# Zeros ahead of TensorE's pauses, another order of the first transfers, and early loads for the last stage

## The edit

A new helper multiplies a tile of zeros by itself into a result buffer, with `start` on the first round only; the convolution that follows then adds to those zeros (`begin=False`). It stands before the first waits of the first convolutions of stage A, before the last two of its fourth convolution, and at the beginning of stage B. VectorE now writes the zeros tile, first of all. The seam tile of unit 0 is loaded from the input in place of a copy from the row tile, and its upper part is cleared by memset in place of a transfer of zeros. The first transfers stand in another order, with the first convolution's weights by themselves, and several waits are on finer semaphores. In stage Q the tile `raw` now shares its memory with `left`, and the sync queue loads `left` for the first four units there; stage B no longer does.

```diff
+def start_from_zero(pe, zeros, ps, rounds):
+    for n in range(rounds):
+        for a in range(2):
+            for c in range(4):
+                pe.matmul(ps[32 * c:32 * c + 32, a, :], zeros[64 * a:64 * a + 64, 0, 0:PAIR],
+                          zeros[64 * a:64 * a + 64, 0, :], start=n == 0, stop=False)
-def conv(pe, begun, weights, ks, ps, first, second):
+def conv(pe, begun, weights, ks, ps, first, second, begin=True):
...
-                                 start=kw == 0, stop=kw == 2)
+                                 start=begin and kw == 0, stop=kw == 2)
 # stage A, sync queue
-            sp.dma_start(weights[:, 0:N_CONV, ...]).then_inc(params_in, 16)
-            sp.dma_start(bias ...), sp.dma_start(mask ...)
-            for n in range(3):
-                load_halves(sp, n, (1,))
+            sp.dma_start(weights[:, 0:1, ...]).then_inc(first_weights_in, 16)
+            load_halves(sp, 0, (1,))
+            sp.dma_start(weights[:, 1:N_CONV, ...]).then_inc(params_in, 16)
+            load_halves(sp, 1, (1,))
+            load_halves(sp, 2, (0, 1))
 # stage A, gpsimd
-            pool.memset(zeros[:, :, :], 0.0).then_inc(ready, 1)
+            pool.memset(x_seam[:, :, :, OFF - 1:OFF + W + 1:W + 1], 0.0).then_inc(ready, 1)
+            for u in range(2):
+                for v in range(2):
+                    pool.dma_start(x_seam[64 * u:64 * u + 32, 0, v, MIDDLE], pair_rows(x, 0, u, v, 0)) \
+                        .then_inc(x_seamed[0], 16)
...
-                    if at + p < n_units:
+                    if 0 < at + p < n_units:
...
-            for q in (32, 96):
-                pool.dma_start(x_seam[q:q + 32, 0, :, MIDDLE], zeros[q:q + 32, :, :]).then_inc(x_seamed[0], 16)
 # stage A, tensor
+            pe.wait_ge(zeros_ready, 1)
+            start_from_zero(pe, zeros, ps[0], 4)
             pe.wait_ge(ready, N_READY)
+            pe.wait_ge(first_weights_in, 16)
+            pe.wait_ge(x_in[0], 128)
...
+                if at == 1:
+                    start_from_zero(pe, zeros, ps[3], 3)
...
-                        pe.wait_ge(h_seamed[1], 2 * n + 4)
                         if j >= 1:
                             pe.wait_ge(o_ready, n)
+                        if j >= n_units - 3:
+                            start_from_zero(pe, zeros, ps[3], 3)
+                        pe.wait_ge(h_seamed[1], 2 * n + 4)
...
+                        if j == 0:
+                            start_from_zero(pe, zeros, ps[1], 3)
+                            pe.wait_ge(params_in, 48)
 # stage A, scalar
-            for n in range(3):
-                load_halves(act, n, (0,))
+            load_halves(act, 0, (0,))
+            act.dma_start(bias ...), act.dma_start(mask ...)
+            load_halves(act, 1, (0,))
 # stage A, vector
+            v.memset(zeros[:, :, :], 0.0).then_inc(zeros_ready, 1)
+            for u in range(2):
+                v.memset(x_seam[64 * u + 32:64 * u + 64, 0, :, MIDDLE], 0.0).then_inc(ready, 1)
 # stage Q, sync queue, after the loop over chunks and ahead of the last stores
+            sp.wait_ge(d_ready, NCH)
+            for n in range(LEFT_AHEAD):
+                sp.dma_start(left[:, n, :, MIDDLE], x2[n:n + 1, :, :, :]).then_inc(left_in, 16)
 # stage B
-            for n in range(4):
-                load(n, n)
+            start_from_zero(pe, zeros, ps[0][0], 6)
             pe.wait_ge(ready, N_READY)
```

More of the change, by code:

```diff
@@ L37 @@
 N_CONV = 6
+LEFT_AHEAD = 4
 def run_steps(eng, step, groups, n_steps, unroll):
@@ L133, in build_phase_a @@
         ps = [ctx.enter_context(nc.psum_tensor(f"ps{k}", [128, 2, W], F32)) for k in range(4)]
+        first_weights_in = sem("first_weights_in")
         params_in = sem("params_in")
+        params_ready = sem("params_ready")
+        zeros_ready = sem("zeros_ready")
         links_in = sem("links_in")
@@ L159, in build_phase_a @@
         block = ctx.enter_context(nc.Block())
-        N_READY = 15
+        N_READY = 12
         def steps(eng, step):
@@ L175, in _ @@
         def _(sp):
-            sp.dma_start(weights[:, 0:N_CONV, :, :, :], weights_d[:, 0:N_CONV, :, :, :]).then_inc(params_in, 16)
-            sp.dma_start(bias[:, 0:N_CONV], bias_d).then_inc(params_in, 16)
-            sp.dma_start(mask[:, :], mask_d).then_inc(params_in, 16)
             def load(n, at):
@@ L186, in load @@
                     sp.wait_ge(y_ready, n - XR + 1)
+                if at == n_units - 1:
+                    sp.wait_ge(zeros_ready, 1)
                 for u in range(2):
@@ L204, in store_difference @@
                     sp.dma_start(dd[bass.ds(n, 1), :, :], dw[0:QUAD, at % XR, 0, :]).then_inc(d_stored[at % XR], 16)
-            for n in range(3):
-                load_halves(sp, n, (1,))
+            sp.dma_start(weights[:, 0:1, :, :, :], weights_d[:, 0:1, :, :, :]).then_inc(first_weights_in, 16)
+            load_halves(sp, 0, (1,))
+            sp.dma_start(weights[:, 1:N_CONV, :, :, :], weights_d[:, 1:N_CONV, :, :, :]).then_inc(params_in, 16)
+            load_halves(sp, 1, (1,))
+            load_halves(sp, 2, (0, 1))
             sp.dma_start(weights[:, N_CONV:2 * N_CONV, :, :, :], weights_d[:, N_CONV:2 * N_CONV, :, :, :]) \
@@ L233, in _ @@
                 pool.memset(t[:, :, :, OFF - 1:OFF + W + 1:W + 1], 0.0).then_inc(ready, 1)
-            pool.memset(x_seam[:, :, :, OFF - 1:OFF + W + 1:W + 1], 0.0).then_inc(ready, 1)
             pool.memset(ident[:, :], 0.0).then_inc(ident_ready, 1)
             pool.memset(ones[:, :], 1.0).then_inc(ident_ready, 1)
-            pool.wait_ge(ready, N_READY)
             def difference(n, at, rounds):
@@ L263, in input_seam @@
                                          x_rows[q:q + 32, at % XR, :, MIDDLE]).then_inc(x_seamed[(at + p) % XR], 16)
-            for q in (32, 96):
-                pool.dma_start(x_seam[q:q + 32, 0, :, MIDDLE], zeros[q:q + 32, :, :]).then_inc(x_seamed[0], 16)
             for n in range(2):
                 input_seam(n, n, 1)
+            pool.wait_ge(ready, N_READY)
             pool.wait_ge(ident_ready, 2)
@@ L292, in step @@
                         pe.wait_ge(h_ready[0], 2 * s)
-                    conv(pe, begun, weights, entries(0, at, n_units), ps[0], x_seam[:, slot, :, :], x_rows[:, slot, :, :]) \
+                    conv(pe, begun, weights, entries(0, at, n_units), ps[0], x_seam[:, slot, :, :], x_rows[:, slot, :, :],
+                         at > 0) \
                         .then_inc(conv_done[0], 1)
@@ L297, in step @@
                     if j < n_units - 1:
-                        pe.wait_ge(h_seamed[1], 2 * n + 4)
                         if j >= 1:
                             pe.wait_ge(o_ready, n)
+                        if j >= n_units - 3:
+                            start_from_zero(pe, zeros, ps[3], 3)
+                        pe.wait_ge(h_seamed[1], 2 * n + 4)
                         conv(pe, begun, weights, entries(3, j, n_units), ps[3], h_rows[1][:, j % 2, :, :],
-                             h_seam[1][:, (j + 1) % 2, :, :]).then_inc(conv_done[3], 1)
+                             h_seam[1][:, (j + 1) % 2, :, :], 0 < j < n_units - 3).then_inc(conv_done[3], 1)
                 if at >= 2 and at - 2 < n_units:
@@ L316, in step @@
                         conv(pe, begun, weights, entries(1, j, n_units), ps[1], h_rows[0][:, j % 2, :, :],
-                             h_seam[0][:, (j + 1) % 2, :, :]).then_inc(conv_done[1], 1)
+                             h_seam[0][:, (j + 1) % 2, :, :], j > 0).then_inc(conv_done[1], 1)
             steps(pe, step)
@@ L325, in _ @@
         def _(act):
-            for n in range(3):
-                load_halves(act, n, (0,))
+            load_halves(act, 0, (0,))
+            act.dma_start(bias[:, 0:N_CONV], bias_d).then_inc(params_in, 16)
+            act.dma_start(mask[:, :], mask_d).then_inc(params_in, 16)
+            load_halves(act, 1, (0,))
+            act.wait_ge(zeros_ready, 1)
+            nc.scalar.activation(bias[:, N_CONV:N_CONV + 1], zeros[:, 0, 0:1], ACT.Relu).then_inc(table_loaded, 1)
             act.wait_ge(ready, N_READY)
-            nc.scalar.activation(bias[:, N_CONV:N_CONV + 1], bias[:, 0:1], ACT.Relu).then_inc(table_loaded, 1)
+            act.wait_ge(params_ready, 4)
             def relu(k, n, at):
@@ L372, in _ @@
                     v.tensor_tensor(mbias[:, 2 * k + edge:2 * k + edge + 1], mask[:, edge:edge + 1],
-                                    bias[:, 2 * k:2 * k + 1], ALU.mult).then_inc(ready, 1)
+                                    bias[:, 2 * k:2 * k + 1], ALU.mult).then_inc(params_ready, 1)
             dve.wait_ge(ready, N_READY)
+            dve.wait_ge(params_ready, 4)
             def even_seam(rows, seam, r, slot, done):
@@ L438, in _, with build_phase_q @@
             dve.wait_ge(scales_ready, 7)
-def build_phase_q(nc, dd, rr, scales, raw, raw_in):
+def build_phase_q(nc, dd, rr, x2, scales, left, raw, raw_in, left_in):
     NB = WH // BLK
@@ L858, in _, with build_phase_b @@
```

(29 more changed lines are left out.)

## The computation

```python
def conv_block(x, w1, b1, w2, b2):          # layers 0, 1 and 3
    out = relu(conv3x3_same(x, w1) + b1)
    return conv3x3_same(out, w2) + b2 + x

def layer2(x):
    x_left = x shifted right by one along W
    xc = x - x_left
    In_max = abs(xc).max()                  # over the whole batch
    x1 = quantise(xc, In_max)               # only image 0 is used below
    ...                                     # least squares per 8x8 block
    rr = where(loss_sum <= 10, fitted, x1)
    return rr + x_left
```

## Where the time went without the edit

| what | before |
|---|---|
| time, median of 3 runs | 4359.36 us (4358.73 to 4359.55) |
| the profiled execution's own time | 4359.16 us |
| its span in the trace | 4357.5 us |
| TensorE matmul (PE) busy | 4196.7 us, 96% |
| VectorE (DVE) busy | 3593.4 us, 82% |
| GpSimd (POOL) busy | 2513.5 us, 58% |
| ScalarE (ACT) busy | 2333.7 us, 54% |
| stage B begins its first matmul | 3008.52 us |

### Its profile

One profiled execution on the slowest core, in us unless ns is written; L12 is line 12 of the kernel. 1 busy time (PEld: TensorE's weight loads), 2 busy tenths in 40 slices (PEclk: granted clock), 3 DMA queues, 4 the chain that ended last, 5 costly groups with the idle time before them and its releaser, 6 DMA issues. The chain is left out here.

```text
span 4357.5 us, 183160 instructions
## 1 busy us (share of the span) xinstructions
PE 4196.7 (96%) x74322; PEld 2234.6 (51%) x74322; DVE 3593.4 (82%) x4249; ACT 2333.7 (54%) x2128; POOL 2513.5 (58%) x3373
## 2 busy tenths in 40 slices
PE   8999999999999999999999997775999999999998
PEld 3455666778874334555555674332533333333333
DVE  5777777777777777777777776997999999999998
ACT  4555555555545555555555554554666666666665
POOL 3444444344434444444444441783988999998998
PEclk9999999999999999999999998897999999999999
DMA  5555555555555655555555553456777777777776
GB/s 148 168 162 168 164 166 165 165 167 163 169 159 168 169 153 152 154 150 155 152 152 153 152 154 92 97 116 173 253 252 252 255 252 252 253 252 251 254 250 199
DMA packets 439670, 792.88 MB, mean 182 GB/s; under 512 B 102912, under 2 KB 135680, under 8 KB 439552
## 3 DMA queue, kind: packets, MB, share of 16 engines
q1 hardware_dynamic: 323168, 520.18, 39.0%
q0 software_dynamic: 114624, 268.63, 21.8%
q10 hardware_dynamic: 1760, 2.36, 0.2%
HBM read 353.51 MB, written 301.99 MB: 150 GB/s over the span
## 5 line engine op out<-in xcount | busy, mean ns | idle before, releaser
L101 PE MATMUL ps<-h_rows,weights 64*32 64x512 f32 x12288 | 1548.2, 590 | 8.9 <-DVE h_seam L378 8.6
L101 PE MATMUL ps<-h_seam,weights 64*32 64x512 f32 x12288 | 1439.7, 590 | 0.0
L914 POOL DMA_DIRECT2D out<-ow_b x2040 | 1212.0, 601 | 138.2 <-issue 77.0
L249 POOL TENSOR_TENSOR dw<-ow 128x1024 f32<-128x1024 f32 x256 | 483.5, 1889 | 1246.7 <-DVE ow L394 1246.7
L378 DVE COPY h_seam<-h_rows 32x1024 f32<-32x1024 f32 x1028 | 702.4, 683 | 595.2 <-ACT h_rows L342 579.0
L342 ACT ACTIVATE h_rows<-ps,bias_t 128x1024 f32<-128x1024 f32 x510 | 568.1, 1114 | 824.0 <-PE ps L101 799.8
L101 PEld LDWEIGHTS ps<-h_rows,weights 64*32 64x32 f32 x12288 | 575.9, 106 | 537.3 <-issue 425.3
L262 POOL DMA_DIRECT2D x_seam<-x_rows x1026 | 618.0, 608 | 331.5 <-DMA x_rows<-x_in 308.5
L101 PE MATMUL ps<-x_seam,weights 64*32 64x512 f32 x6168 | 778.8, 592 | 19.0 <-DMA x_seam<-x_rows 14.0
L101 PE MATMUL ps<-y_seam,weights 64*32 64x512 f32 x6168 | 774.7, 589 | 0.9 <-DVE y_seam L378 0.9
L101 PE MATMUL ps_b<-x_seam_b,weights 64*32 64x512 f32 x6168 | 724.4, 590 | 25.3 <-DVE x_seam_b L1054 24.0
(11 more groups left out here) (115 smaller groups left out, 5752.0 us busy)
## 6 DMA issues: line engine op xcount, KB each, us to landing
x_seam<-x_rows POOLq DMA_DIRECT2D x1026, 128.0 KB, 2.8
layer_rows<-ow SPq DMA_DIRECT2D x256, 512.0 KB, 3.2
left<-layer_rows SPq DMA_DIRECT2D x256, 512.0 KB, 4.1
out<-ow_b POOLq DMA_DIRECT2D x2040, 64.0 KB, 2.9
x_rows<-x_in SPq DMA_DIRECT2D x2036, 64.0 KB, 2.3
fit<-layer_rows SPq DMA_DIRECT2D x504, 128.0 KB, 3.9
layer_differences<-dw SPq DMA_DIRECT2D x128, 128.0 KB, 2.9
raw<-layer_differences SPq DMA_DIRECT2D x64, 256.0 KB, 5.9
```

What stands on the lines that cost most here:

```text
L101: last = pe.matmul(ps[32 * c:32 * c + 32, a, :], weights[64 * a:64 * a + 64, ks[p], p, kw, :], src[64 * a:64 * a + 64, e, OFF - 1 + kw:OFF ...
L249: pool.tensor_tensor(dw[:, slot, :, :], ow[:, slot, :, MIDDLE], ow[:, slot, :, OFF - 1:OFF + W - 1], ALU.subtract).then_inc(d_ready, 1)
L914: eng.dma_start(pair_rows(out, g, u, v, m + p), ow[q:q + 32, slot, v, :]).then_inc(done, 16)
```

## On the chip

Change in run time: -0.25%.

The changed kernel takes 4348.17 us (median of 10 runs, 4344.70 to 4349.29), the kernel before 4358.86 us beside it (4356.93 to 4360.39). The ratio is 0.9975 with a 95% interval of 0.9966 to 0.9984: faster by 10.7 us, a quarter of one per cent (0.16 to 0.34%, which reaches to both sides of the 0.2% that the forecast's chances are told by). The profiled execution took 4348.80 us, its span is 10.7 us shorter than before.

A forecast was written before the change was run, and what follows sets the result against it. The prediction took the long loops to be bound by TensorE, busy 96% of the span and unchanged there; start 9, drain 2 and last stage 3.5 us sum to 14.5 us, so 4345 us, range 4339 to 4352.

The forecast's parts named there:

- the forecast's chances: Whole kernel: faster by over 0.2%: 0.80; within 0.2%: 0.16; slower by over 0.2%: 0.04.
- the start: Stage A's first convolutions: second gains 7 us by an earlier seam copy, next two 1 to 2 each; 9 us.
- the drain: Where the first stage drains, clock at 0.71: zeros in the wait before keep the clock up; 2 us.
- stage B: Last stage's beginning: first convolution at full clock 2 us, next units' earlier data 1.5 us; 3.5 us together.
- The zeros at the start: Before the first convolution: four rounds end at 7.6 us, convolution ends at 10.2; full clock takes 2.6 us, not about 5.1.
- from the next units' earlier data: Last stage's beginning: 1.5 us gained beyond the 2 us of the first convolution running fast.
- the fit loads: Last stage's beginning: load that VectorE begins on comes 1 us sooner without the early rows sharing the queues.
- the way to slower: Zeros end after their data, 2 to 3 us in six places, reordered loads gain nothing: 4370 us; slower by over 0.2%: 0.04.

## Afterwards

### Why the prediction was right, and where it was not

The forecast was 4345 us, 4339 to 4352; measured were 4348.17. That it came so near is luck. The places that the edits aim at gave 6.7 us of the 14.5 forecast (3.3 at the start for 9, 1.7 in the drain for 2, 1.7 in stage B for 3.5), and 4.5 us that were not forecast, at a loop's exit that the diff does not touch, made up for more than half of what was missing.

The start was the step that failed. The forecast said: with the first unit's data in place at 7 us, the second convolution waits for its seam copy only until about 14.5, begins 7 us sooner "and keeps most of the clock", 9 us with what follows. The first convolution did begin at 7.66 us in place of 13.98. But the seam of the second unit landed at 19.64, and before it had landed at 19.55: it did not come sooner at all. Before, that landing was hidden behind the wait for the first convolution's result, which lasted until 21.47, so no more than 1.9 us could be had here unless the copy itself came sooner. It was issued later, at 13.69 in place of 10.95, since the unit's rows, behind other first transfers in the new order, landed at 13.08 in place of 10.34. So the second convolution began at 19.78, 1.7 us sooner, and after an idle of 6.78 us at half clock. The start gave 3.3 us, not 9. Other loads at the same time are what holds the copy up: with the third unit's loads held back until the second seam had landed, the convolution followed 3.5 us behind the copy's issue, not 6.1, and began at 16.05; the third unit's seam was then late, and the loop was entered only 1.6 us sooner. The wrong thought was to move one wait away and to put the next at a time that no row of the kernel before showed.

The zeros at the start did what was argued, but little: taken out alone, with the transfers' new order kept, the loop is entered 1.4 us later. The other 1.9 us of the start's 3.3 come from the transfers.

The drain was right: 2 us forecast, 1.7 measured, at a granted clock of 0.95 where it was 0.71. All four kernels with these zeros have the last unit 8.3 us behind the one before it, all four without them 9.9 to 10.0.

Stage B was mis-sized: 3.5 us forecast, 1.7 measured to its first result. The forecast had put the first convolution at its old place but at full clock, for 2 us; that came, 2.2 us at the second convolution. The 1.5 us more "from the next units' earlier data" did not: the fit loads did come 1.5 us sooner (1 us forecast), but the third convolution waited 1.75 us, before 1.27, for a seam copy that VectorE makes behind those of the first convolution's result. And what the forecast named as the way to slower, zeros that end after the data they wait for, happened here in small: the first convolution began 1.6 us after its seam was ready.

Not forecast at all was 4.5 us at the exit of stage A's first loop, where the diff does nothing. It is the largest single piece of the 10.7 us. Before, TensorE idles 2.5 us there while an instruction queue starts to move code again, and then runs at half clock. In the changed kernel 80 more matmuls ahead of the loop put the exit at another place of the program, and no idle is there. That the place decides, and not the zeros' work or chance, is shown by short matmuls ahead of an otherwise unchanged kernel before: with 80 or 40 the idle is gone, with 64 (256 instructions, one whole 16 kB transfer) it is there again, 14.94 us between two results that are else 10.3 apart; and 48 put into the changed kernel bring it back. Why just this place stalls is not shown, nor does any row name the code's transfer as what TensorE waits for.

The Trainium skill, in "Runtime: NRT & Kernel Launch", section "Instruction fetch mechanics", says that an engine's instruction memory is refilled in 16 KiB blocks of 256 instructions, and that a taken branch out of the blocks at hand stalls until its target is fetched. The traces agree on the blocks' size (17 transfers for 0.28 MB) and show an idle of 2.5 us at a loop's edge, though here it comes where the loop falls through, not where it jumps.

So of the 10.7 us of the two profiled executions, 6.7 belong to what the edits aim at (3.3 start, 1.7 drain, 1.7 stage B), and where code happens to lie gave 4.5 us at one loop exit. At another exit it may have taken some back: behind stage B's second loop the changed kernel has an idle of 1.29 us that the kernel before has not, and units 253 and 254 then take 1.6 us longer than before; with 48 short matmuls put in, both are gone. The 0.8 us lost at the entry of the second loop is not of place alone: with the third unit's loads held back, the same TensorE program took 10.37 us for that unit, not 11.80 (before 11.00). Another edit of TensorE's program can undo the 4.5 us: taking the start's zeros out brought 3.5 of them back. And the whole times hardly show them: 80 short matmuls alone made the kernel 2.0 us faster, with an interval from 6 us faster to 2 us slower, and the 48 that brought 2.6 us back at this exit made the changed kernel no slower (4347.95 us). What place is worth over the whole kernel stays open.

### What to carry to other kernels

When a wait is moved away, look up in the trace of before when the next one's data lands, and what will be in flight beside it: here the first convolution came 6.3 us sooner and the second 1.7, since its seam landed at 19.6 us as before. Zeros that keep the clock should end before the data comes; in stage B the first convolution began 1.6 us after its data was there. For effects of a few microseconds, line up both traces at the same piece of work, unit by unit: a step at a loop's edge, where the diff does nothing, can be a sign of the code's place and not of the idea.

### What the runs showed of the hardware that was not expected

- The first loop's exit on TensorE cost 2.1 to 2.7 us of idle, and with the half clock behind it 2.6 to 4.6 us, or nothing, by where the exit lies modulo 256 instructions.
- An idle of 6.78 us put TensorE at half clock, and so did one of 2.53 us at the loop's exit (29 records in 2 us behind it) and one of 2.51 us at the start (one group of matmuls of 0.67 to 0.77 us, then 1.05 us from 21.94 on). One of 2.78 us in the drain did not (up to 2671.82; granted clock 1.00 from 2672 to 2678), while the next, of 2.88 us, did (0.50 from 2682 to 2684).
- The convolution that waits for the second unit's seam followed 3.5 us or 6.1 us behind the copy's issue, by whether the next units' loads were in flight; in the kernel before a piece of the same copy took 8.1 us to land.
